# The second half of the last weights in columns that the last slice leaves, gathered rows moved out of the second slice's columns, and four sets of gathered rows

## The edit

Fourteen sets of gathered rows replace twelve: six that are used once lie in the second slice's columns, and eight in turn in another part of memory. The loads of the second slice are issued between the gathers, each at a set given by `ROWS_AT`, where they were issued after the last gather. The last sorting step (`S3`) moves behind the first stage's chunks and its matmuls into the gathering, and the bias for each slot is formed on GpSimd. The second half of the last weights is loaded in pieces of 128 columns into what each chunk of the last slice leaves, as soon as that chunk is done, where it was loaded when the whole last slice was done. The second tile of `inter` is loaded after the last chunk's store, with no part of it before. The last stage has four sets of gathered rows, where it had three, the fourth in the columns of constants.

```diff
-XG = 12
+XG = 14
+XE = 6
+NU = 4
 KB = 1024
 
 OFF_C, OFF_W1, OFF_XT, OFF_ST, OFF_LO = 17 * KB, 31 * KB, 95 * KB, 179 * KB, 206 * KB
 W1BANKS = [0, 1, 2, 7, 3, 4]
+ROWS_AT = {9: 3, 13: 4, 16: 5, 19: 0, 22: 1, 25: 2, 28: 6, 31: 7}
...
-SORT_AT = {49: 1, 52: 2, 53: 3, 54: 4, 55: 5, 56: 6, 59: 7, 60: 8, 61: 9}
+SORT_AT = {49: 1, 52: 2, 53: 3, 54: 4, 55: 5, 56: 6, 59: 7}
+BIAS_AT = {55: 0, 56: 1, 57: 2, 58: 3}
...
-    vl["S", 3] = len(vl)
     for b in range(NBK):
         if b == 2 * SB:
             for i in range(KC):
                 tr["Y", NT - 1, i] = len(tr)
+        if b == 4 * SB:
+            tr["S", 3] = len(tr)
...
-    xg = [place("xg%d" % i, [128, D], BF16, OFF_W1 + 32 * KB + 2 * KB * i) for i in range(XG)]
+    xg = [place("xg%d" % i, [128, D], BF16, OFF_W1 + 32 * KB + 2 * KB * i if i < XE else OFF_LO + 2 * KB * (i - XE))
+          for i in range(XG)]
...
-    wo_sb = [place("wo_sb%d" % h, [128, 16 * D], BF16, OFF_W1 + 32 * KB * h) for h in range(2)]
+    wo_sb = place("wo_sb", [128, 16 * D], BF16, OFF_W1)
     it = [[place("itA0", [128, 16 * TT], BF16, OFF_LO), place("itB0", [128, 16 * TT], BF16, OFF_XT)],
           [place("itA1", [128, 16 * TT], BF16, OFF_XT + 16 * KB), place("itB1", [128, 16 * TT], BF16, OFF_XT + 32 * KB)]]
-    xu = [place("xu%d" % b, [128, D], F32, OFF_XT + 48 * KB + 8 * KB * b) for b in range(3)]
-    xnu = [place("xnu%d" % b, [128, D], BF16, OFF_XT + 52 * KB + 8 * KB * b) for b in range(3)]
-    yu = [place("yu%d" % b, [128, D], BF16, OFF_XT + 54 * KB + 8 * KB * b) for b in range(3)]
+    off_u = [OFF_XT + 48 * KB + 8 * KB * b for b in range(3)] + [OFF_C]
+    xu = [place("xu%d" % b, [128, D], F32, off_u[b]) for b in range(NU)]
+    xnu = [place("xnu%d" % b, [128, D], BF16, off_u[b] + 4 * KB) for b in range(NU)]
+    yu = [place("yu%d" % b, [128, D], BF16, off_u[b] + 6 * KB) for b in range(NU)]
...
+        def xb(b):
+
+            return (b, 1) if b < XE else (XE + (b - XE) % (XG - XE), (b - XE) // (XG - XE) + 1)
+
+        def left(k, ch):
+
+            return w1k[1][k][:, :].rearrange("p (e i) -> p e i", e=E)[:, :, ch * 128:(ch + 1) * 128]
...
-                        free = g_of(SL - 1, CH - 1, 5)
-                        sy.wait_ge(w_R[free % NWB], nth(free, NWB))
-                        sy.dma_start(out=it[1][0][:, :], in_=inter[1, :, 0:16, :]).then_inc(d_it[1][0], 16)
-                        free = g_of(SL - 1, CH - 1, 7)
-                        sy.wait_ge(w_R[free % NWB], nth(free, NWB))
-                        sy.dma_start(out=it[1][1][:, 0:12 * TT], in_=inter[1, :, 16:28, :]).then_inc(d_it[1][1], 16)
                 for r in range(NR):
                     sy.wait_ge(d_st[r], stored(r, IC))
                 sy.dma_start(out=it[0][1][:, 12 * TT:16 * TT], in_=inter[0, :, 28:32, :]).then_inc(d_it[0][1], 16)
                 sy.wait_ge(w_R[(NG1 - 1) % NWB], nth(NG1 - 1, NWB))
                 for dst, src in ((bo_rep, bo), (gam_rep, gam), (bet_rep, bet)):
                     sy.dma_start(out=dst[:, :], in_=src[:].rearrange("(o d) -> o d", o=1).broadcast_to([128, D])).then_inc(d_rep, 16)
-                sy.dma_start(out=it[1][1][:, 12 * TT:16 * TT], in_=inter[1, :, 28:32, :]).then_inc(d_it[1][1], 16)
-                for t in range(2, NT):
+                for t in range(1, NT):
                     for h in range(2):
-                        sy.wait_ge(u_R, 4 * (t - 1))
+                        if t >= 2:
+                            sy.wait_ge(u_R, 4 * (t - 1))
                         sy.dma_start(out=it[t % 2][h][:, :], in_=inter[t, :, 16 * h:16 * h + 16, :]).then_inc(d_it[t % 2][h], 16)
...
-                    if b >= XG:
-                        last = TR["G", b - XG, 1]
-                        g.wait_ge(tr_R[last % 2], nth(last, 2))
+                    if XE <= b:
+                        i = (b - XE) // 2
+                        if b >= XG:
+                            ends = [TR["G", b - (XG - XE), 1]]
+                        else:
+                            ends = [TR["Y", NT - 2 + i // 2, 4 * (i % 2) + 2], TR["Y", NT - 2 + i // 2, 4 * (i % 2) + 3]]
+                        for last in ends:
+                            g.wait_ge(tr_R[last % 2], nth(last, 2))
                     g.indirect_dma_start(
-                        out=xg[b % XG][:, :], out_offset=None, in_=xnr[:, :],
+                        out=xg[xb(b)[0]][:, :], out_offset=None, in_=xnr[:, :],
                         in_offset=bass.IndirectOffsetOnAxis(ap=idx_s[:, b:b + 1], axis=0),
-                    ).then_inc(d_g[b % XG], 16)
+                    ).then_inc(d_g[xb(b)[0]], 16)
...
+                def bias(e):
+
+                    b3 = b1sel[:, :].rearrange("p (j c) -> p j c", j=NSLOT)
+                    db = bias_step[:, :].rearrange("p (j c) -> p j c", j=NSLOT)
+                    d1 = work[:, 448:448 + IC]
+                    first_ = b1cm[:, 0:IC].rearrange("p (o c) -> p o c", o=1).broadcast_to([128, NSLOT, IC])
+                    if e == 0:
+                        g.wait_ge(v_ge, 1)
+                    else:
+                        past = work[:, 224 + 32 * e:224 + 32 * e + NSLOT]
+                        g.tensor_tensor(d1, b1cm[:, e * IC:(e + 1) * IC], b1cm[:, (e - 1) * IC:e * IC], OP.subtract)
+                        g.drain()
+                        g.tensor_tensor(db, d1.rearrange("p (o c) -> p o c", o=1).broadcast_to([128, NSLOT, IC]),
+                                        past.rearrange("p (j o) -> p j o", o=1).broadcast_to([128, NSLOT, IC]), OP.mult)
+                        g.drain()
+                        g.tensor_tensor(b3, first_ if e == 1 else b3, db, OP.add)
+                        if e < E - 1:
+                            g.drain()
+                        else:
+                            g.drain().then_inc(g_b1, 1)
...
+                    if n in BIAS_AT:
+                        bias(BIAS_AT[n])
...
-                load_rows(1, 6)
-                load_rows(1, 7)
-                for k in (3, 4, 5, 0, 1, 2):
-                    b = NBK - XG + (2 * k + XG - (NBK - XG) % XG) % XG + 1
-                    last = TR["G", b, 1]
-                    g.wait_ge(tr_R[last % 2], nth(last, 2))
-                    load_rows(1, k)
+                    if b in ROWS_AT:
+                        k = ROWS_AT[b]
+                        if k < 3:
+                            last = TR["G", 2 * k + 1, 1]
+                            g.wait_ge(tr_R[last % 2], nth(last, 2))
+                        elif k == 6:
+                            last = TR["S", 3]
+                            g.wait_ge(tr_R[last % 2], nth(last, 2))
+                        load_rows(1, k)
                 for s in range(2, SL):
                     last = g_of(s - 2, CH - 1, NSLOT - 1)
                     g.wait_ge(w_R[last % NWB], nth(last, NWB))
                     load_w1(s)
-                for q in range(8):
-                    if q % 4 == 0:
-                        last = g_of(SL - 2 + q // 4, CH - 1, NSLOT - 1)
-                        g.wait_ge(w_R[last % NWB], nth(last, NWB))
+                last = g_of(SL - 2, CH - 1, NSLOT - 1)
+                g.wait_ge(w_R[last % NWB], nth(last, NWB))
+                for q in range(4):
                     g.dma_start(
-                        out=wo_sb[q // 4][:, (q % 4) * 4 * D:(q % 4 + 1) * 4 * D].rearrange("p (c h) -> p c h", c=4),
+                        out=wo_sb[:, q * 4 * D:(q + 1) * 4 * D].rearrange("p (c h) -> p c h", c=4),
                         in_=wo[q * 512:(q + 1) * 512, :].rearrange("(c p) h -> p c h", p=128),
                     ).then_inc(d_wos[q], 16)
+                for q in range(4, 8):
+                    last = g_of(SL - 1, q - 4, NSLOT - 1)
+                    g.wait_ge(w_R[last % NWB], nth(last, NWB))
+                    for k in range(KC):
+                        c, half = 4 * q + k // 2, k % 2
+                        g.dma_start(
+                            out=left(k, q - 4),
+                            in_=wo[c * 128:(c + 1) * 128, half * TT:(half + 1) * TT].rearrange("p (e i) -> p e i", e=E),
+                        ).then_inc(d_wos[q], 16)
 
                 def gather_unit(n):
-                    b = n % 3
-                    if n >= 3:
-                        g.wait_ge(v_o, n - 2)
+                    b = n % NU
+                    if n >= NU:
+                        g.wait_ge(v_o, n - NU + 1)
                     off = bass.IndirectOffsetOnAxis(ap=idx_u[:, n:n + 1], axis=0)
...
+                gather_unit(3)
                 unit(0)
                 unit(1)
                 for n in range(NB):
                     if n + 2 < NB:
                         unit(n + 2)
                     scatter(n)
-                    if n + 3 < NB:
-                        gather_unit(n + 3)
+                    if n + NU < NB:
+                        gather_unit(n + NU)
...
+                def do_S3():
+                    n = TR["S", 3]
+                    te.wait_ge(v_pos, 2)
```

(90 more changed lines are left out.)

## The computation

```python
xn = _layernorm(x, axis=-1)                                # x: 16 x 2048 x 1024
# layer 0: s = xn + recurrent mix of rmsnorm(xn), 8 heads of 128
f = maximum(sigmoid(r @ w_forget.T), 0.9); v = r @ w_input.T; o = sigmoid(r @ w_output.T)
def step(h, inp):                                          # over time, h: 128 x 128 per head
    h = ft[..., None] * h + (1 - ft)[..., None] * vt[..., None, :]
    return h, ot * h.sum(axis=-1)
s = xn + ys
# feed-forward with one of four experts for each row
expert_idx = argmax(xn @ W_router)                         # E = 4
h = gelu(einsum('th,ehi->tei', xn, W1) + b1)               # I = 4096
intermediate = einsum('te,tei->ti', one_hot(expert_idx, E), h)
y = layernorm(intermediate @ Wo + bo + xn) * ln_gamma + ln_beta
x = x + s * silu(y)
```

## Where the time went without the edit

| | |
|---|---|
| time, median of 3 runs | 1591.59 us (1578.42 to 1642.41) |
| profiled execution, its own time | 1571.01 us |
| span of its slowest core (core 7) | 1569.4 us (cores: 1537.2 to 1569.4) |
| TensorE busy | 1371.8 us, 87% |
| VectorE, ScalarE, GpSimd busy | 34%, 41%, 29% |
| DMA moved | 213.73 MB, mean 136 GB/s |
| chain that ended last, largest shares | TensorE 49%, DMA 20%, GpSimd 11% |
| loads of first-layer weights (L413) | 64 of 512 KB, median 21.8 us from issue to landing |

### One profiled run, no edit

The page is one execution under the profiler, slowest core; times in us unless marked ns, Lnnn a source line. Parts: engine busy times, 40 slices in busy tenths (PEclk is TensorE's granted clock), DMA queues, the critical chain, the costliest instruction groups (busy, mean ns, idle before and its releaser), DMA issues.

```text
span 1569.4 us, 28474 instructions; the slowest of 8 cores (1537.2 to 1569.4 us)
## 1 busy us (share of the span) xinstructions
PE 1371.8 (87%) x8148; PEld 742.8 (47%) x8148; DVE 530.8 (34%) x872; ACT 646.3 (41%) x1062; POOL 447.8 (29%) x386
## 2 busy tenths in 40 slices
PE   2878999987888499999999999999999989889950
PEld 2434445534565266666666666644444434334420
DVE  2376877788220000000000000001643535435554
ACT  4577797532553144444444444410322222212222
POOL 2001111325341001010110100023554646456664
PEclk9999999998898699999999999999999989999985
DMA  9633343453569927482929456496455354453332
GB/s 175 176 81 108 95 131 125 92 97 102 145 105 151 153 70 133 102 156 62 182 60 217 98 119 145 111 249 210 147 201 200 112 197 131 178 188 121 113 111 98
DMA packets 113401, 213.73 MB, mean 136 GB/s; under 512 B 6376, under 2 KB 80240, under 8 KB 111216
## 3 DMA queue, kind: packets, MB, share of 16 engines
q0 software_dynamic: 59904, 109.60, 33.9%
q1 hardware_dynamic: 53360, 102.31, 20.6%
HBM read 193.02 MB, written 67.11 MB: 166 GB/s over the span
## 4 chain that ended last, share of the span: by engine, by line
PE 49%; DMA 20%; POOL 11%; issue 8%; DVE 6%; ACT 4%; DVEq 2%; ACTq 1%; POOLq 0%; SPq 0%; another core or an unknown queue 0%
PE bank L689 35%; DMA xu<-x,idx_u 12%; PE bank L601 8%; POOL yu L469 4%; DMA w<-w 3%; POOL yu L460 3%; POOL out L473 2%; POOL xnu L459 2%; PE bank L727 2%; DMA inter<-st 2%; ACT junk L784 2%; DVE s_sb L958 2%; DMA x_a<-x 1%; PE bank L669 1%; DMA x_b<-x 1%
## 5 line engine op out<-in xcount | busy, mean ns | idle before, releaser
L689 PE MATMUL bank<-xT,w 128*128 128x374 bf16 x3584 | 581.1, 324 | 33.0 <-DMA w<-w 27.2
L689 PEld LDWEIGHTS bank<-xT,w 128*128 x3584 | 351.7, 98 | 250.7 <-issue 42.0
L765 ACT ACTIVATE st<-bank,b1sel 128x374 f32 x448 | 256.8, 573 | 347.8 <-PE bank L689 343.6
L1226 DVE TENSOR_TENSOR yv<-bank,xnb 128x512 f32<-128x512 f32 x64 | 41.2, 686 | 781.0 <-PE bank L727 609.6
L727 PE MATMUL bank<-wo_sb,itA 128*128 128x512 bf16 x1024 | 234.3, 389 | 27.0 <-DVEq L1228 25.1
L727 PE MATMUL bank<-wo_sb,itB 128*128 128x512 bf16 x1024 | 227.4, 381 | 3.4 <-DMA itB<-inter 3.4
L727 PEld LDWEIGHTS bank<-wo_sb,itA 128*128 128x128 bf16 x1024 | 101.8, 100 | 155.5 <-issue 40.9
L413 POOL DMA_DIRECT2D w<-w x64 | 47.7, 779 | 397.4 <-PE bank L689 375.9
L727 PEld LDWEIGHTS bank<-wo_sb,itB 128*128 128x128 bf16 x1024 | 100.6, 98 | 125.6 <-issue 6.2
L896 ACT ACT_TABLE_LOAD x32 | 41.1, 1283 | 262.5 <-DVEq L1236 262.5
L398 POOL TENSOR_SCALAR f_sb<-f_sb 128x512 f32<-128x512 f32 x64 | 51.0, 796 | 302.2 <-ACT f_sb L829 302.0
(11 more groups left out here) (171 smaller groups left out, 1127.2 us busy)
## 6 DMA issues: line engine op xcount, KB each, us to landing
w<-w POOLq DMA_DIRECT2D x64, 512.0 KB, 21.8
inter<-st SPq DMA_DIRECT2D x32, 1024.0 KB, 10.2
itA<-inter SPq DMA_DIRECT2D x8, 2048.0 KB, 9.7
itB<-inter SPq DMA_DIRECT2D x6, 2048.0 KB, 14.7
x_a<-x SPq DMA_DIRECT2D x4, 2048.0 KB, 13.2
xnr<-xn SPq DMA_DIRECT2D x8, 1024.0 KB, 7.3
x_b<-x SPq DMA_DIRECT2D x4, 2048.0 KB, 12.9
ysr<-ytm SPq DMA_DIRECT2D x16, 512.0 KB, 6.0
```

What stands on the lines that cost most here:

```text
L689: ins = te.matmul(bank[W1BANKS[n % NWB]][:, 0:SW], w1k[s % 2][k][:, bass.ds(v, 128)], xT[:, (j * KC + k) * XS:(j * KC + k) * XS + SW], sta ...
L765: ins = sc.activation(st[row(c)][:, bass.ds(v, SW)], bank[W1BANKS[n % NWB]][:, 0:SW], AF.Gelu, bias=b1sel[:, j * IC + c:j * IC + c + 1])
L1226: v.tensor_tensor(yv[b][:, half * TT:(half + 1) * TT], bank[2 * (n % 4) + half][:, :], xnb[b][:, half * TT:(half + 1) * TT], OP.add)
```

## On the chip

New time over old: 0.9351, so faster.

The changed kernel takes 1481.53 us (median of 3 runs, 1479.51 to 1485.58) against 1591.59 us. The ratio of its undisturbed runs to those of the kernel before is 0.9351, with a 95% interval of 0.9248 to 0.9454; it leaves out one run of the kernel before (1642.41 us), which lies 4% above the fastest and so counts as slow. The profiled execution took 1481.53 us; its slowest core, core 0, spans 1479.7 us, where the slowest core before spanned 1569.4 us. Lines of the changed kernel: L746 is the first-layer matmul (L689 before), L789 the last matmul (L727), L726 the transposes of gathered rows (L669), L516 and L517 GpSimd's two additions for a unit (L468, L469), L1276 VectorE's eviction (L1226).

A forecast was written before the change was run, and what follows sets the result against it. The prediction took TensorE to bound the last stage once a fourth set was added. Its terms, 62 + 8 + 24 + 6 - 8 = 92 us, led to about 1500 us from the median, 1486 us from the lowest run; it predicted 1490 us, 1458 to 1530.

The forecast's parts named there:

- TensorE would bound the stage: Last stage: with a fourth set of gathered rows, TensorE's 396.06 us set the time; 1507 us, 62 us less.
- the last unit's own chain: End of the last stage: 19.2 us from the last unit's eviction to the end, added after TensorE's end at 1488 us.
- the granted clock: Last stage: some 8 us more gained if TensorE's granted clock of 0.97 becomes 1.
- the second slice's weights: Before the second slice: issuing its weights between gathers from the ninth on saves 24 us; TensorE waited 27.2 us.
- the sorting step and the bias: Gathering: taking the last sorting step and the bias off VectorE's path saves 6 us; TensorE waited 6.3 us there.
- gathers held up behind weights: Gathering: weights in the same queue delay gathers that have eight sets in turn, a cost of 8 us.
- the strongest objection: Gathering: eight loads each hold later gathers 21.8 us, 174 us of stalls, about 1674 us; slower by over 2%: 0.03.
- The early second half of the last weights: Last weights: loading their second half early saves perhaps 4 us and pays for itself by shorter runs; counted 0.
- The later load of the second tile of `inter`: Second tile of `inter`: loading it later was counted as 0 us.

## Afterwards

### Why the prediction was right

**What made the kernel faster.** The main cause is the fourth set of gathered rows in the last stage. With it alone, added to the kernel before, the time was 0.9527 of it (0.9482 to 0.9573), some 75 us of 1583 us; with it alone taken out of the changed kernel, only 0.9885 (0.9839 to 0.9931) was left, some 18 us. With three sets GpSimd issued a unit's gathers after the scatter before, waited for them, and only then did its two additions: 190.3 us of waiting, in 30 of 32 units. With four sets a gather flies while the unit before is worked on; 31.2 us of waiting are left. TensorE, which had waited 25.1 us for VectorE and had been done 56 us ahead of the end, now works without a gap at 13.81 us a unit and ends 20 us ahead of the end. The last stage fell from 537.4 to 462.8 us in the mean over cores; the two runs with the sets exchanged gave 537.2 us with three and 467.2 us with four.

**The last stage: right in mechanism, near in size.** The prediction said that TensorE would bound the stage, since GpSimd and VectorE were busy for little more than half of it, and that the last unit's own chain of 19.2 us would stay. It counted 62 us, and 8 us more for the granted clock, 70 us in all. With the fourth set alone the stage fell by 70.2 us in the mean (537.4 to 467.2 us), and with the whole change by 74.6 us. The clock came out as assumed: 1.00 instead of 0.97, with no pause in TensorE's work; 28 units that kept TensorE busy for 396.06 us now take 387 us (28 times 13.81), 9 us less where 8 us were counted. The tail came out at 19.4 us.

The other 4.4 us of the stage had no term in the prediction. Before, five of the eight cores waited at the start of the stage for the last part of the first tile of `inter` (`PE bank L727 <- DMA itB<-inter: 3.4, 1, 3.4` on the core that ended last; 9.1 us at most, 3.3 us in the mean). With the fourth set alone that wait is 3.6 us in the mean; in the changed kernel no core has it. That the second tile is now loaded behind this part fits, but was not tested by itself.

**Ahead of the last stage: the direction right, the terms mis-sized.** The prediction counted 24 us for the second slice's weights, 6 us for the sorting step and the bias, and 8 us against them for gathers held up behind weights. In the traces:

- TensorE's wait for the weights was 8.7 to 27.2 us over the cores before, 17.0 us in the mean, and is gone on every core. The 27.2 us from which the prediction started belonged to the core that ended last.
- Late gathers cost TensorE 5.6 to 20.7 us, 12.7 us in the mean, where it had not waited for them before. With the weights issued behind the gathers 2.4 us of this were left, so some 10 us come from the weights. That is more than the 8 us counted, and far below the 174 us of the strongest objection, that each load would hold the gathers behind it for its whole landing time.
- The transposes of the last tile, which came behind the sorting step and the bias before, start at 392.1 us in the mean instead of 399.7 us: 7.6 us, against 6 us counted. No run had this part of the change alone.

These three make 11.9 us (17.0 - 12.7 + 7.6), while the start of the last stage moved by only 7.3 us in the mean; the other 4.6 us are not traced to one row. These are single executions, and that of the kernel before was a short one: its mean core spans 1552.5 us, against 1561.7 us over ten undisturbed runs. By times, the change without the fourth set is worth about 18 us, where the terms of the prediction make 22 us.

**That the loads go between the gathers matters, not only that they have columns free.** With the rows moved out of the way but the loads issued behind the last gather, the kernel took 1519.92 us, 38 us more than the 1481.53 us of the changed kernel, and TensorE waited 46.5 us in the mean for the weights. The DMA engines were about half idle while rows were gathered (0.50 of the time at 420 to 440 us before) and full afterwards (0.91 to 1.10 from 460 to 540 us), when chunks' stores and more weights come. With the early loads they are full in the same 20 us (1.05), and TensorE waits some 10 us longer for gathers, far less than the 46.5 us. Whether the full engines or the shared queue holds those gathers up is not told apart. Why that run waited longer than the kernel before, which issued the same loads later still (454.7 to 481.3 us against 455 to 461 us), is open. The run issued them in one burst and in another order, and neither was tested by itself. The software queue moved 7.63 MB between 455 and 550 us there, and the second slice is only 4.2 MB (eight loads of 512 KB), so loads of the next slice shared the engines; in the kernel before it moved 6.98 MB in 77 us, which does not tell the two apart.

**The early second half of the last weights** was counted as 0, between a saving of 4 us and its shorter runs. Loaded in large rows when the whole last slice was done, with the rest as changed, it made TensorE wait 6.1 us in the mean, where the slowest core of the changed kernel waits 1.5 us and the others not at all. So it is worth about 6 us by this wait, and the shorter runs did not eat it up as was counted; the times (1487.4 us against 1481.53 us) do not settle it. The later load of the second tile of `inter` cost TensorE 0.6 us on one core and nothing on the others.

**The sum.** Predicted were 92 us and 1490 us, from 1458 to 1530 us; measured were 1481.53 us, 110 us less than the median before and 103 us less by the ratio (0.0649 of 1591.59 us). The two profiled executions are 89.7 us apart on their slowest cores: 74.6 us of the last stage and 7.3 us ahead of it in the mean, and 7.8 us because the slowest core now ends 9.1 us after the mean core instead of 16.9 us. The rest of the measured gain is that the two undisturbed runs of the kernel before took 7 and 21 us longer than its profiled execution (1571.01 us). So the total came out closer than its parts, and that is in part luck: the terms ahead of the last stage add up to 22 us where these traces show 7 to 12 us, and the narrower spread and the 4.4 us at the start of the stage, which were not counted, made up for it.

### What to carry to other kernels

An engine that issues its own gathers and then waits for them pays their landing time in each turn of its loop: look for a row of waits with as many entries as the loop has turns, and add one set of buffers before touching any instruction. Then compare each engine's busy time with the slowest one's, to see who bounds the loop afterwards; the new time is that engine's time and the last turn's own chain. Here it paid to issue transfers where the DMA share was low (0.5), even ahead of urgent ones: the wait that they cause there (10 us) has to be weighed against the wait where the share is at 1 (46.5 us).

### What was not expected of the hardware

VectorE's product of gate and rows (`yu<-yu,gz`, L1303 after) took 691 ns on the average before and takes 2924 ns now, with the same shapes; the run with three sets put back has 692 ns again, and the fourth set alone gives 2350 ns. With four sets it meets GpSimd's two additions, which now start as soon as the gathers are issued. The timeline of GpSimd, then of VectorE (start us, us):

```profile
1296.51 2.15 POOL L516 TENSOR_TENSOR xnb<-xnu,bo_rep 128x1024 f32<-128x1024 bf16 x1
1298.60 2.12 POOL L517 TENSOR_TENSOR yu<-yu,xnu 128x1024 bf16<-128x1024 bf16 x1
```

```profile
1296.86 4.43 DVE L1303 TENSOR_TENSOR yu<-yu,gz 128x1024 bf16<-128x1024 bf16 x1 [0.26 <-issue]
...
1308.94 0.69 DVE L1303 TENSOR_TENSOR yu<-yu,gz 128x1024 bf16<-128x1024 bf16 x1 [0.26 <-issue]
```

The product that began 0.35 us after GpSimd's first addition ended at 1301.29 us, 0.57 us after the second one had ended (1300.72 us); the next one, which met none, took 0.69 us. By these times VectorE stood still for both additions, and did its work afterwards. The Trainium skill says that a VectorE instruction with two SBUF inputs contends with GpSimd's reads and that the later one "fully blocks" for the whole instruction (SBUF — State Buffer, section "SBUF: two separate sides", on the port pair that the two share); the trace agrees, by 4.43 us against 0.69 us, and here the block held over two GpSimd instructions in a row. It costs TensorE nothing here, which takes 13.81 us a unit and waits 0.6 us for VectorE in all; it is most of VectorE's extra busy time (72 us over 32 units, 2924 - 691 ns each, of 93.5 us: 624.3 us busy after, 530.8 us before).
